# A bias split moved from VectorE to ScalarE and GpSimd in a two-layer attention and expert kernel

## The diff under test

ScalarE makes `b13_hi` at the end of its casts of step 5, and GpSimd makes `b13_lo` after its low parts of step 6. VectorE's two instructions in step 5 are gone. The values and the transfers are the same.

```diff
@@ gpsimd
             for s in range(STEPS0):
                 lows(LOWS0, s)
+                if s == 6:
+                    pool.wait_ge(sem("b13_parts"), 1)
+                    nc.gpsimd.tensor_tensor(b13_lo[:], b13[:], b13_hi[:].bitcast(F32), ALU.subtract).then_inc(sem("b13_parts"), 1)
@@ scalar
                 casts(CASTS0, s)
+                if s == 5:
+                    act.wait_ge(s_small, 16 * NSMALL)
+                    nc.scalar.activation(b13_hi[:], b13[:], ACT.Copy).then_inc(sem("b13_parts"), 1)
                 if s % 2 == 0:
                     values_copy0(s // 2)
@@ vector
                 if s == 3:
                     route_rest(0)
-                if s == 5:
-                    dve.wait_ge(s_small, 16 * NSMALL)
-                    nc.vector.tensor_copy(b13_hi[:], b13[:]).then_inc(sem("b13_parts"), 1)
-                    dve.wait_ge(sem("b13_parts"), 1)
-                    nc.vector.tensor_tensor(b13_lo[:], b13[:], b13_hi[:].bitcast(F32), ALU.subtract).then_inc(sem("b13_parts"), 1)
                 if s in GATES[0]:
```

## The program it belongs to

```python
x = L0_attn_x                      # (4, 256, 256)
xn = layernorm(x)                  # layer 0: 16 heads of 128, 8 experts, top 2
x = x + attn0(xn) * silu(ffn0(xn))
xn = layernorm(x)                  # layer 1: 32 heads of 64 on 8 kv heads, 16 experts, top 6
x = x + attn1(xn) * silu(ffn1(xn))

def expert_step(y, params):        # layer 1: every expert is computed for every token
    W1, B1, W2, B2, W3, B3, c = params
    h = silu(xf @ W1.T + B1) * (xf @ W3.T + B3)
    return y + c[:, None] * (h @ W2.T + B2), None
```

## Baseline

| | before |
|---|---|
| time, median of 2 runs (lowest, highest) | 249.6 us (248.59, 250.61) |
| time of the profiled execution | 246.57 us |
| its span on the slowest core | 244.8 us |
| TensorE busy | 219.2 us (90%) |
| VectorE, ScalarE, GpSimd busy | 148.4, 150.2, 128.4 us (61, 61, 52%) |
| chain that ended last | TensorE 26%, VectorE 5%, ScalarE 1% of the span |
| most moved in a slice of 6.12 us | 338 GB/s |
| attention weights of a pair | 768 KB, 6.4 us from issue to landing |
| gate and up weights of an expert chunk | 704 KB, 5.8 us from issue to landing |
| down weights of an expert chunk | 384 KB, 5.1 us from issue to landing |

### Profiler output for the unedited kernel

One profiled execution on the slowest core, in us unless ns is written; L12 is line 12 of the kernel. 1 busy time (PEld: TensorE's weight loads), 2 busy tenths in 40 slices (PEclk: granted clock), 3 DMA queues, 4 the chain that ended last, 5 costly groups with the idle time before them and its releaser, 6 DMA issues. The chain is left out here.

```text
span 244.8 us, 4695 instructions; the slowest of 8 cores (239.2 to 244.8 us)
## 1 busy us (share of the span) xinstructions
PE 219.2 (90%) x1536; PEld 198.4 (81%) x1536; DVE 148.4 (61%) x434; ACT 150.2 (61%) x371; POOL 128.4 (52%) x182
## 2 busy tenths in 40 slices
PE   7498889999999999999885987877999999999793
PEld 2297778999999999999774876765989999998692
DVE  1448648666757346457634697798249787655333
ACT  2368378897587399865733138476256745777631
POOL 4008029759979138899408226716703935264800
PEclk9999999999999999999998899999579999999998
DMA  5928960999639403353682503610050351001000
GB/s 124 312 92 249 287 214 12 283 246 296 236 117 338 175 3 130 129 185 129 191 313 90 182 3 118 200 47 0 3 182 3 120 171 77 1 23 45 0 3 21
DMA packets 8880, 32.73 MB, mean 134 GB/s; under 512 B 1287, under 2 KB 1944, under 8 KB 8856
## 3 DMA queue, kind: packets, MB, share of 16 engines
q1 hardware_dynamic: 8856, 32.42, 41.0%
HBM read 32.24 MB, written 0.13 MB: 132 GB/s over the span
## 5 line engine op out<-in xcount | busy, mean ns | idle before, releaser
L417 POOL TENSOR_TENSOR gu_lo<-gu_raw,gu_hi 128x352 fp32r<-128x352 f32 x38 | 34.8, 938 | 28.6 <-ACT gu_hi L891 28.6
L417 POOL TENSOR_TENSOR a_lo<-a_raw,a_hi 128x256 fp32r<-128x256 f32 x46 | 32.9, 744 | 22.9 <-ACT a_hi L891 22.9
L417 POOL TENSOR_TENSOR d_lo<-d_raw,d_hi 128x256 fp32r<-128x256 f32 x36 | 26.0, 749 | 8.0 <-ACT d_hi L891 8.0
L483 PE MATMUL ps<-gu_hi,xt_hi 128*128 128x352 f32 x76 | 24.8, 326 | 0.1
L485 PE MATMUL ps<-gu_hi,xt_lo 128*128 128x352 f32 x76 | 24.5, 322 | 0.0
L484 PE MATMUL ps<-gu_lo,xt_hi 128*128 128x352 f32 x76 | 24.4, 322 | 0.0
L891 ACT ACTIVATE a_hi<-a_raw 128x512 fp32r<-128x512 f32 (+1 forms) x28 | 18.7, 696 | 8.8 <-DMA a_raw<-in_q 7.5
L891 ACT ACTIVATE gu_hi<-gu_raw 128x704 fp32r<-128x704 f32 x28 | 21.7, 794 | 2.3 <-PE ps L485 2.3
L483 PE MATMUL ps<-d_hi,ht_hi 120*128 120x256 f32 x57 | 17.6, 309 | 3.1 <-DVE ht_lo L1139 3.1
L1332 DVE CUSTOM_DVE_ANT_0 ps<-ps,first 128x128 f32<-128x128 f32 (+1 forms) x32 | 10.9, 382 | 14.7 <-PE ps L616 14.6
L1041 ACT ACTIVATE prb<-ps,negmax 128x256 f32<-128x256 f32 x32 | 14.8, 475 | 6.4 <-DVE negmax L1451 6.4
(11 more groups left out here) (181 smaller groups left out, 713.6 us busy)
## 6 DMA issues: line engine op xcount, KB each, us to landing
gu_raw<-in_gu SPq DMA_DIRECT2D x14, 704.0 KB, 5.8
a_raw<-in_att SPq DMA_DIRECT2D x12, 768.0 KB, 6.4
d_raw<-in_d SPq DMA_DIRECT2D x14, 384.0 KB, 5.1
a_raw<-in_q SPq DMA_DIRECT2D x4, 512.0 KB, 8.0
w_out<-in_att SPq DMA_DIRECT2D x4, 512.0 KB, 7.4
bqkv<-in_bqkv SPq DMA_DIRECT2D x3, 512.0 KB
xs<-in_x SPq DMA_DIRECT2D x2, 256.0 KB, 5.8
first<-in_first SPq DMA_DIRECT2D x1, 312.0 KB, 8.8
```

Of the source, the lines that this page charges most:

```text
L417: last = nc.gpsimd.tensor_tensor(lo[:, c], raw[:, c], hi[:, c].bitcast(F32), ALU.subtract)
L483: nc.tensor.matmul(dst, l_hi, r_hi, start=start, stop=False)
```

## Expected

The prediction took TensorE to bound the kernel where the change acts. It summed 249.6 + 0.7 - 0 = 250.3 us, lowered to 250.0 us as the profiled execution was at 246.57, with a range from 247.9 to 252.4 us.

## On the chip

New time over old: 1.0173, so slower.

The changed kernel takes 251.25 us, median of 11 runs, against 247.06 us of 10 runs of the kernel before: the ratio is 1.0173, with a 95% interval of 1.0134 to 1.0213. It is slower by some 4.2 us; the interval reaches to both sides of 1.02. The kernel before had read 249.6 us in its first two runs, and settled lower with more of them.

What follows compares the result with a forecast made beforehand.

Steps and rivals of the forecast that it cites:

- Taking 1.27 us off VectorE gains nothing: Step 5: VectorE's bias parts cost 0.57 and 0.70 us; it then idles 0.56 us awaiting TensorE's scores, so removal shortens nothing.
- ScalarE and GpSimd have room: Each of the two engines can take one small added instruction of about half a microsecond.
- The queue is held some 10 us longer: Low part after v4 ends near 74.1 us; six transfers hold 5.0 us; next weights issue at 79.1 us, 10.3 later.
- Chunk 5 lands near 91.2 us and ScalarE waits about 2: 3328 KB at 338 GB/s take 10.1 us; ScalarE wants the second gate and up piece at about 89.3 us.
- TensorE is charged 0.5 to 1 us of it, being a step ahead: Steps 10 and 11: ScalarE lags 2 us; TensorE, about a step ahead of most ScalarE feeds, loses 0.5 to 1.
- charged the change with 0.7 us: The sum's only nonzero term, added to 249.6 us for TensorE's share of ScalarE's lag; VectorE's removed work counts 0.
- the other side: Strongest opposing case: transfers land in time and VectorE's 1.27 us come off where it feeds TensorE in step 5: 248.4 us.

## Afterwards

### Why the prediction was right about the chain and short on its size

The main cause: moving the subtraction to GpSimd made the low bias part ready at 74.60 us instead of 63.72, and six small transfers that wait for it stand in the one transfer queue ahead of 3,328 KB of weights, the last of which are the gate and up weights of expert chunk 5. These then land after ScalarE has reached their cast. ScalarE waits 1.9 to 4.2 us, depending on the core, and TensorE 0.9 to 3.2 us. With the queue reordered so that the weights go first, and all engines' work left as changed, the kernel took 246.97 us, ratio 0.9991 to the kernel before (0.9949 to 1.0033), against 1.0173 of the changed kernel. With one wait more in the transfer queue of the kernel before, for the low part of `v4`, which GpSimd makes ahead of the subtraction in the changed kernel, and no work moved, it took 253.6 us, ratio 1.026.

- **Taking 1.27 us off VectorE gains nothing: right.** It was idle until the next scores before the change and is idle longer after it. The stretch from the first to the last of ScalarE's eight copies of values in layer 0 was 78.8 us before. With the weights first in the queue, or with GpSimd's subtraction some 5 us earlier, it is 78.8 us on all cores again, and the kernel takes 246.97 and 246.92 us.
- **ScalarE and GpSimd have room: right.** The two instructions take 0.25 and 0.32 us, less than the half microsecond each that was allowed, and less than VectorE's 0.57 and 0.70.
- **The queue is held some 10 us longer: right.** Forecast was a ready part at 74.1 us and the first weights at 79.1, 10.3 us later than before; measured were 74.60 and 79.64, 10.9 us later. The Trainium skill, "DMA: Bandwidth & Descriptors", section "Anatomy of one DMA — SWDGE (gpsimd) path", says that the engines that move data do not wait on semaphores, and that any wait is done by the sequencer that issues, ahead of dispatch. The trace agrees for SyncE's queue: nothing behind the bias rows leaves before 79.64 us.
- **Chunk 5 lands near 91.2 us and ScalarE waits about 2: mis-sized, and the largest error.** It landed by 93.9 us on the slowest core, a wait of 4.12 us. The forecast let the 3,328 KB (3.41 MB) run alone for 10.1 us at 338 GB/s, the best slice of the page, from about 81.1 us. They began at about 82 us and took 11.9. Core 6 moved 3.78 MB in that time, at 318 GB/s. So the rate was a little lower, and the forecast's sum left out what was issued right behind: the 384 KB of chunk 5's down weights, issued 0.5 us later, moved beside the piece that ScalarE waited for and landed 0.9 us after it. By 338 GB/s the 3.78 MB would have taken 11.2 us; so of the 1.8 us more some 1.1 are the pieces left out and 0.7 the rate.
- **TensorE is charged 0.5 to 1 us of it, being a step ahead: a little low, and without a row behind it.** The slack was 1.0 us on every core, however long ScalarE stood. All beyond it passed on in full, 3.1 us of 4.12 on the slowest core. Of the 2 us that were forecast 1.0 would have passed on, the upper end of the charge; of the wait as it was, far more did.
- **The clock was not in the sum at all, a term left out.** On the five cores where TensorE idled 2.4 us or more, the granted clock fell to 0.50 to 0.78 between 96 and 102 us, and the stretch of copies grew by 1.8 to 3.1 us beyond the wait itself. On the three where it idled 0.9 to 1.4 us, the clock stayed at 1.00 and that surplus was 0.3 us.
- **The slowest core sets the time.** A forecast from one core's rows gives one value; ScalarE's waits spread by 2.3 us over the cores. The longest one alone does not decide either: in the profiled execution the stretch grew most on core 3, by 6.1 us, and core 6 ended last.

So the 250.0 us forecast came near 251.25 us, and its range held it, by luck: the first reading of the kernel before, 249.6 us, was 2.5 us above the 247.06 of all ten runs. The forecast charged the change with 0.7 us, and it cost 4.2, six times as much; counted from 247.06 the same sum gives 247.8 us. Core 6's stretch grew by 4.9 us: 1.0 is what a wait of 2 us passes on to TensorE, 2.1 the wait beyond these 2, and 1.8 goes with the clock. The forecast had also given the other side 248.4 us, with VectorE's 1.27 us coming off; that never happened.

Behind the wait stands ScalarE's order. The Trainium skill, "TensorE: Matmul & The Clock Gate", section "Architectural detail: the array is 16× 32×32, not 1× 128×128", calls the queues of ScalarE and VectorE strictly first in, first out. The trace agrees: for 4.12 us ScalarE did nothing, although VectorE had made the input of the next exponentials by 90.0 us, and it began them at 94.97 us, only after the cast. With ScalarE's casts of the gate and up weights of chunk 5 put one and two steps later and the queue held as in the changed kernel, nobody waited for chunk 5, the clock stayed at 1.00, and the time was 248.99 us, ratio 1.0072; TensorE lost 1.0 us at a place that this edit itself had crowded.

Open: why the same transfers land so differently from core to core. In the kernel before with the one wait more in its queue, ScalarE waited for chunk 5 until 15.9 us after the first of the weights was issued on one core (79.68 to 95.58 us) and until 11.2 us after it on another (75.95 to 87.14), each core by its own clock; the one moved 283 GB/s meanwhile (82.0 to 95.6 us), the other 388 (78.0 to 87.1). No run changed what the other cores load at the same time. Open too is why on a second chip, where the kernel before took 254.56 us and the changed one 254.76, the loss does not show in the medians. And open is whether the moved work gains a little where the queue is held: the changed kernel was 0.8% below the kernel with the one wait more on the first chip (ratios 1.0173 and 1.026) and 0.7% below it on the second (254.76 and 256.63 us), though with the queue not held the moved work brought no gain clear of the noise (0.9991).

### What to carry to other kernels

Before moving a small piece of work to an idler engine, look up who waits for its result, and what stands in order behind that waiter: here 0.32 us of work held 3.4 MB of weights for some 11 us. Put small transfers that depend on late results behind the bulk loads, or the work that feeds them at the first gap of its new engine; either alone brought the kernel back to the time before. An in-order engine should reach a load's first use no sooner than a held queue can deliver it, and in reckoning the time of delivery, what is issued right behind the wanted piece counts too: here it moved beside it.

### What the runs showed that was not expected

- VectorE took 0.57 us to round the 99x64 tile and 0.70 us for the subtraction; ScalarE did the first in 0.25 us and GpSimd the second in 0.32 us.
- Six transfers of 8.2 KB hold the queue 5.0 us, 0.8 us each, where one of 704 or 768 KB mostly takes 0.33 to 0.5 us to issue. In the bunched queue the second load of attention weights took 1.87 us.
- A clock that falls is not decided by the wait alone. In the changed kernel a core whose TensorE idled 2.4 us fell to 0.77 in the next six microseconds; with the one wait more in the queue of the kernel before, a core that idled 2.8 us stayed at 1.00 and its stretch grew by 3.2 us, while another that idled 2.7 us fell to 0.72 and grew by 4.6.
